# A graph network on one core: two of three layers gather dense tiles of 128 edges, and their products run over pairs of tile and block

## The diff under test

- Layers 1 and 2 gather the edges as they lie, in 1664 full tiles (416 groups), by straight-line code on GpSimd with row numbers kept in `rowi`, into a ring of 32 tiles (8 groups). SyncE frees and reports ring places.
- Products still run in 440 groups of 4, now over pairs of tile and block: a tile that crosses a block boundary is used by two pairs, and lanes outside the block get a zero in the one-hot. ScalarE copies the four tiles of a group out of the ring into `staged`, from which TensorE reads; in layer 1 the copy of the table part out of PSUM moves from ScalarE to VectorE, and its store from SyncE's queue to ScalarE's.
- Layer 0 keeps its 1760 gathers and its buffers, with the pairs as its tiles.
- A stage between the message network and the accumulators builds the pair tables `loc`, `row`, `typ`, `maps`, `rowi`, `frees` from the sorted edges. The message network's ScalarE no longer keeps the first three.
- The lane numbers that the one-hots are compared with are read from PSUM (`lanes`), and layer 0's `node` one-hot is built by four instructions and not by one.
- The 128 spare records behind the edges name different rows.

The core of the diff (the path for unsorted edges, constants and renamed semaphores left out):

```diff
+        RB = 2 * DEEP
+        RT = RB * G
+        LEAD = RB // 2
+        assert TE % (RB * G) == 0
...
+        def window_values(e, lane, g, most):
+
+            _, values = nc.values_load_multi_w_load_instructions(
+                maps[lane:lane + 1, bass.ds(g * G, G)], engines=[e.engine], min_val=0, max_val=most,
+                skip_runtime_bounds_check_because="the places are multiples of a tile within this range")
...
+                    e.iota(tail[:, ROW:ROW + 1], [[1, 1]], base=0, channel_multiplier=R,
+                           allow_small_or_imprecise_dtypes=True).then_inc(s_spread, 1)
...
-                    e.wait_ge(s_tail, 1)
-                    e.memset(tail[:, ROW:ROW + 1], 0.0).then_inc(s_tail, 1)
...
-                            tiles = bass.ds(g1 * G, G)
-                            e.wait_ge(s_loc, g1 + 1)
-                            e.wait_ge(s_typ, g1 + 1)
-                            e.wait_ge(s_late, g1 + 1)
-                            settle(e)
-                            e.activation(loc[:, tiles], here[h1][:, :], ACT.Copy)
-                            e.activation(row[:, tiles], late[h1][:, :, ROW - WORDS], ACT.Copy)
-                            e.activation(typ[:, tiles], kind[h1][:, :], ACT.Copy).then_inc(s_tab, 1)
...
+        clear(counted[MARK:])
+
+        rowi = sb("rowi", [P, TE], I32)
+        parts = sb("parts", [P, GROUPS, 3], I32)
+        frees = sb("frees", [1, TE // G], I32)
...
+            def pieces(e, field, signal):
+
+                for j in range(T // CH):
+                    clear_window(e, px[j][:, :])
+                    for n in range(NCH):
+                        lo, hi = max(n * P, j * CH), min(n * P + SPAN, (j + 1) * CH)
+                        if lo < hi:
+                            mm = e.matmul(px[j][:, lo - j * CH:hi - j * CH], field[:, n, :], hot[:, n, lo - n * P:hi - n * P],
+                                          start=False, stop=True, skip_group_check=True)
+                    mm.then_inc(signal, 1)
...
+                    with e.Else():
+                        for n, a in enumerate((dst, src, edge_type)):
+                            e.dma_start(ints[:, n, 0:NCH - 1, :], a[0:(NCH - 1) * P * P].rearrange("(c t l) -> t c l", t=P, l=P))\
+                             .then_inc(s_in, 16)
...
+                    e.memset(ends[:, NB - 1:NB], float(E))
+                    then_wait(e.tensor_scalar(ends[:, 0:NB - 1], starts[:, 0, 1:NB], AHEAD, None, ALU.add))
+                    then_wait(e.tensor_copy(endi[:, :], ends[:, :]))
+                    then_wait(e.tensor_scalar(endi[:, :], endi[:, :], 7, None, ALU.arith_shift_right))
+                    then_wait(e.tensor_copy(ends[:, :], endi[:, :]))
+                    then_wait(e.tensor_tensor(lasts[:, :], ends[:, :], iota[:, 1:NB + 1], ALU.add))
...
+                    for j in range(T // CH):
+                        cols = slice(j * CH, (j + 1) * CH)
+                        e.wait_ge(s_blk, j + 1)
+                        then_wait(e.tensor_scalar(blk_d[:, cols], px[j][:, :], float(NB - 1), float(P), ALU.min, ALU.mult))
+                        slot = blk_d[0:32, cols].rearrange("p (g k) -> p g k", k=G)
+                        then_wait(e.tensor_tensor(maps[0:32, cols].rearrange("p (g k) -> p g k", k=G), slot,
+                                                  slot[:, :, 0:1].broadcast_to([32, CH // G, G]), ALU.subtract))
+                        e.tensor_scalar(maps[0:1, cols], px[j][0:1, :], float(NB - 1), float(R), ALU.min, ALU.mult)
+                        e.scalar_tensor_tensor(out=tileof[:, cols], in0=blk_d[:, cols], scalar=-1.0 / P, in1=iotat[:, cols],
+                                               op0=ALU.mult, op1=ALU.add).then_inc(s_used, 1)
+                    e.wait_ge(s_used, T // CH)
+                    for n in range(NCH):
+                        wide = min(SPAN, T - n * P)
+                        ins = e.tensor_scalar(hot[:, n, 0:wide], tileof[:, n * P:n * P + wide], tiles[:, n:n + 1], None, ALU.is_equal)
+                    ins.then_inc(s_hot, 1)
...
+                    then_wait(e.tensor_copy(tilei[:, :], tileof[:, :]))
+                    then_wait(e.tensor_scalar(parts[:, :, 2], tilei[:, :].rearrange("p (g k) -> p g k", k=G)[:, :, G - 1], 2, None,
+                                              ALU.arith_shift_right))
+                    e.tensor_scalar(parts[:, :, 2], parts[:, :, 2], 1.0, None, ALU.add)
+                    then_wait(e.tensor_scalar(tilei[:, :], tilei[:, :], int(math.log2(RT)), None, ALU.arith_shift_right))
+                    then_wait(e.tensor_copy(turns[:, :], tilei[:, :]))
+                    then_wait(e.scalar_tensor_tensor(out=turns[:, :], in0=turns[:, :], scalar=-float(RT), in1=tileof[:, :],
+                                                     op0=ALU.mult, op1=ALU.add))
+                    e.tensor_scalar(maps[32:64, :], turns[32:64, :], float(P), None, ALU.mult)
+                    e.wait_ge(s_free, 1)
+                    then_wait(e.tensor_scalar(freei[:, :], pf[0:1, :], float(G - 1), None, ALU.add))
+                    then_wait(e.tensor_scalar(freei[:, :], freei[:, :], 2, None, ALU.arith_shift_right))
+                    then_wait(e.tensor_copy(freef[:, :], freei[:, :]))
+                    then_wait(e.scalar_tensor_tensor(out=freef[:, :], in0=freef[:, :], scalar=1.0, in1=iotat[0:1, 0:TE // G],
+                                                     op0=ALU.add, op1=ALU.add))
+                    e.tensor_scalar(frees[:, :], freef[:, :], float(GROUPS), None, ALU.min)
+                    for j in range(T // CH):
+                        cols = slice(j * CH, (j + 1) * CH)
+                        e.wait_ge(s_dst, j + 1)
+                        e.tensor_tensor(loc[:, cols], px[j][:, :], blk_d[:, cols], ALU.subtract).then_inc(s_loc, 1)
...
+                @block.tensor
+                def _(e):
+                    e.wait_ge(s_past, 1)
+                    for j in range(T // CH):
+                        e.matmul(px[j][:, :], onesb[0:NB, :], past[0:NB, j * CH:(j + 1) * CH], start=True, stop=True).then_inc(s_blk, 1)
+                    e.wait_ge(s_past, 2)
+                    e.matmul(pf[:, :], onesb[0:NB - 1, :], done[0:NB - 1, :], start=True, stop=True).then_inc(s_free, 1)
+                    e.wait_ge(s_used, T // CH)
+                    e.wait_ge(s_hot, 1)
+                    e.wait_ge(s_fld, 1)
+                    pieces(e, dstf, s_dst)
+                    e.wait_ge(s_fld, 2)
+                    for n in range(0, NCH, G):
+                        h = n // G % 2
+                        wait(e, s_rowi, n // G - 1)
+                        for k in range(min(G, NCH - n)):
+                            mm = e.transpose(pt[h][:, k, :], rowf[:, n + k, :], identf[:, :])
+                        mm.then_inc(s_row, 1)
+                    e.wait_ge(s_fld, 3)
+                    e.wait_ge(s_loc, T // CH)
+                    pieces(e, typf, s_typ)
+                    e.wait_ge(s_typd, T // CH)
+                    pieces(e, rowf, s_pair)
...
+                if dense:
+                    ring = sb("ring", [P, RT * P], c=c)
+                    staged = [blk_s[:, h * G * P:(h + 1) * G * P].rearrange("p (k f) -> p k f", k=G) for h in range(2)]
+                    s_landed, s_free, s_staged = sem("tiles_landed", c), sem("buffers_free", c), sem("rows_staged", c)
+                else:
+                    idx = [sb(f"idx{b}", [P, 2 * G], I32, c) for b in range(4)]
+                    got = [sb(f"got{b}", [P, G, P], c=c) for b in range(DEEP)]
+                hotw = [blk_d[:, h * G * P:(h + 1) * G * P].rearrange("p (k n) -> p k n", k=G) for h in range(2)]
...
+                lanes = psum("lanes", [P, P], c=c)
+                s_lanes = sem("lanes_set", c)
...
+                        def tile_group(j, i, b):
+                            if not (isinstance(j, int) and j < RB - LEAD):
+                                pairs_done = e.value_load(frees[0:1, bass.ds(j + LEAD - RB, 1)], min_val=1, max_val=GROUPS)
+                                e.wait_ge(s_prod, pairs_done + G0)
+                                e.sem_inc(s_free, 1)
+                            e.wait_ge(s_got[b], (16 * G) * (i + 1))
+                            e.sem_inc(s_landed, 1)
...
+                            if not dense:
+                                wait(e, s_st[0], 16 * (g - 1))
+                                e.activation(yst[h][:, :], ps_y[h][:, :], ACT.Copy).then_inc(s_ya, 1)
                             wait(e, s_root, g)
                             settle(e)
-                            e.activation(anext[:, bass.ds(m * P + quarter * NR, NR)], ps_r[h][:, :], ACT.Identity,
+                            e.activation(anext[:, bass.ds(m * P + quarter * NR, NR)], ps_r[h % len(ps_r)][:, :], ACT.Identity,
                                          bias=bl[:, 0:1]).then_inc(s_root, 1)
+                            if dense:
```

(115 more changed lines are left out.)

126 lines of the change are left out of this document (117 added, 9 removed).

## What the kernel has to compute

```python
def _fast_rgcn_layer(x, src, tgt, edge_type, W_r, root_r, bias_r):
    N, d = x.shape
    R = W_r.shape[0]          # 16 relations
    seg = tgt * R + edge_type
    msg = x[src]
    agg = jax.ops.segment_sum(msg, seg, num_segments=N * R).reshape(N, R, d)
    cnt = jax.ops.segment_sum(jnp.ones_like(edge_type, dtype=x.dtype), seg, num_segments=N * R).reshape(N, R, 1)
    agg = agg / jnp.clip(cnt, 1.0, None)
    out = jnp.einsum('nrd,rdo->no', agg, W_r)
    out = out + x @ root_r + bias_r
    return out
...
edge_index = jnp.stack([src, dst])
h = jnp.maximum(_layernorm(x, axis=-1), 0.0)
x = x + _L0_gnn_ref(h, edge_attr_20, edge_weight, src, dst, ...)
h = jnp.maximum(_layernorm(x, axis=-1), 0.0)
x = x + _L1_gnn_ref(edge_index, edge_type_16, h, L1_gnn_W, L1_gnn_root, L1_gnn_bias)   # three such layers, ReLU between
```

## Baseline

| | |
|---|---|
| time, median of 3 runs | 10703.91 us (10701.33 to 10704.11) |
| the profiled execution, its own time | 10699.42 us |
| its span in the trace | 10697.7 us |
| granted TensorE clock, mean | 0.767 |
| PE busy | 7913.1 us (74%) |
| DVE busy | 5956.7 us (56%) |
| ACT busy | 3710.7 us (35%) |
| POOL busy | 7001.0 us (65%) |

### Its profile

The page is one execution under the profiler, slowest core; times in us unless marked ns, Lnnn a source line. Parts: engine busy times, 40 slices in busy tenths (PEclk is TensorE's granted clock), DMA queues, the critical chain, the costliest instruction groups (busy, mean ns, idle before and its releaser), DMA issues. The chain is left out here.

```text
span 10697.7 us, 240672 instructions
## 1 busy us (share of the span) xinstructions
PE 7913.1 (74%) x43300; PEld 5363.9 (50%) x43301; DVE 5956.7 (56%) x17970; ACT 3710.7 (35%) x11494; POOL 7001.0 (65%) x7295
## 2 busy tenths in 40 slices
PE   2688889888899977777777677777777455555554
PEld 2567667666676445555555444444444333333333
DVE  6877778777897566666666433333333233333332
ACT  4688888888101433333333222222222000000000
POOL 3577777777100057777777577777777577777775
PEclk7799999999999988888888777777777555555555
DMA  7533333332577744444444544444444422221225
GB/s 206 149 75 75 75 75 76 75 75 71 142 188 206 282 134 103 102 102 103 102 102 102 87 106 104 104 105 104 105 104 102 56 52 52 52 52 52 52 52 84
DMA packets 1044477, 1083.81 MB, mean 101 GB/s; under 512 B 470715, under 2 KB 801016, under 8 KB 1031603
## 3 DMA queue, kind: packets, MB, share of 16 engines
q0 software_dynamic: 225280, 456.18, 21.2%
q1 hardware_dynamic: 687892, 559.67, 17.8%
q10 hardware_dynamic: 131231, 67.13, 2.5%
HBM read 566.94 MB, written 521.79 MB: 102 GB/s over the span
## 5 line engine op out<-in xcount | busy, mean ns | idle before, releaser
L1861 POOL DMA_INDIRECT got<-relation_products,idx x5280 | 5057.3, 958 | 1811.4 <-issue 1420.0
L1969 PE MATMUL ps_a<-hotw,got 128*128 128x128 f32 x10560 | 2253.7, 380 | 1913.0 <-DMA got<-relation_products,idx 1643.8
L1969 PEld LDWEIGHTS ps_a<-hotw,got 128*128 128x128 f32 x10560 | 1915.0, 272 | 2426.3 <-issue 2426.3
L1167 POOL DMA_INDIRECT messages_by_src_block<-msg,pos x1760 | 1735.0, 986 | 617.0 <-issue 529.8
L1884 DVE TENSOR_TENSOR acc<-acc,ps_a 128x512 f32 x880 | 604.4, 687 | 1922.5 <-PE ps_a L1969 1917.5
L1958 PE MATMUL ps_y<-wl,hT 128*128 x1760 | 1405.6, 893 | 0.0
L1884 DVE TENSOR_TENSOR acc_odd<-acc_odd,ps_a 128x512 f32 x440 | 302.6, 688 | 1485.5 <-PE ps_a L1969 1478.4
L1875 DVE TENSOR_SCALAR hotw<-iota,loc,wgt 128x128 f32<-128x128 f32 x3520 | 987.2, 363 | 12.0 <-PEq L185 12.0
L1804 ACT ACTIVATE idx<-row 128x8 int32 (+1 forms) x666 | 138.4, 208 | 2176.1 <-PE ps_a L1969 2162.0
L237 PE MATMUL ps_a<-zerob,onesb 1*128 1x512 bf16 x1760 | 814.8, 463 | 94.7 <-issue 69.9
L1823 ACT ACTIVATE yst<-ps_y 128x512 f32<-128x512 f32 x880 | 525.4, 597 | 830.9 <-PE ps_y L1958 585.1
(11 more groups left out here) (261 smaller groups left out, 13388.7 us busy)
## 6 DMA issues: line engine op xcount, KB each, us to landing
relation_products<-yst SPq DMA_DIRECT2D x880, 256.0 KB
relation_products<-yst SPq DMA_DIRECT2D x100, 1024.0 KB, 4.0
got<-relation_products,idx POOLq DMA_INDIRECT x5280, 2.5
rec<-edges_by_dst_block SPq DMA_DIRECT2D x1760, 33.5 KB
msg<-messages_by_src_block SPq DMA_DIRECT2D x880, 64.5 KB, 2.0
msg<-messages_by_src_block ACTq DMA_DIRECT2D x880, 64.5 KB, 2.0
edges_by_dst_block<-rec SPq DMA_DIRECT2D x103, 536.0 KB, 3.6
messages_by_src_block<-msg,pos POOLq DMA_INDIRECT x1760
```

The source lines that it names most:

```text
L1167: e.indirect_dma_start(out=msgs, out_offset=bass.IndirectOffsetOnAxis(ap=pos[h][:, k:k + 1], axis=0), in_=msg[h][:, k, :], in_offset=None, ...
L1861: e.indirect_dma_start(out=got[b % DEEP][:, k, :], out_offset=None, in_=yrows, in_offset=bass.IndirectOffsetOnAxis(ap=idx[b // 2][:, at:at ...
L1969: mm = e.matmul(ps_a[h][:, bass.ds(slot[k], P)], got[b][:, k, :], hotw[h][:, k, :], start=False, stop=True, skip_group_check=True)
```

## A guess before measuring

The prediction took GpSimd's gather issue to bound all three layers. From 10704 us it took 240 for gathers left out and 50 for shorter ones, added 90 for the new stage: 10504, predicted as 10505 us, range 10430 to 10640.

## Timing with the edit

New time over old: 1.0335, so slower.

| | before | after |
|---|---|---|
| time, median of 3 runs | 10703.91 us | 11062.17 us (11057.91 to 11066.19) |
| ratio, 95% interval | | 1.0335 (1.0312 to 1.0359) |
| span of the profiled execution | 10697.7 us | 11056.0 us |

The account below looks back on a forecast made before the run.

Parts of the forecast that it names:

- GpSimd sets the pace in all three layers, so a gather left out is worth its 1.25 us: Layers 1 and 2: 96 gathers left out of each, 192 x 1.25 = 240 us saved, all on the path.
- 50 us from shorter gathers, by the lane numbers in PSUM: All layers: VectorE no longer reading lane numbers from SBUF takes 10 ns off each of 5088 gathers, an estimated 50 us.
- 90 us for the new stage, 40 of them for three passes of products: Ahead of layer 0: three passes of some 17 fp32 products, 40 us; with VectorE's chain, loads and barriers 90 us added.
- What is added inside the layers stays hidden: Layers: a product group gets 4.7 us in place of 5.0; ScalarE's tile copies (1.2 us a group) and TensorE still fit.
- If it turns out slower, then by ScalarE's longer list of work in layer 1, 10,890 us: Layer 1: ScalarE's in-order list couples with TensorE's, a group takes 5.6 us, the layer 2464 not 2080; slower's chance 0.11.
- The sum, 10704 - 240 - 50 + 90: Whole kernel: old time less gathers left out, less shorter gathers, plus the new stage, giving 10504 us.

Follow-up runs that it names:

- the mended kernel: The changed kernel with the limit of the flag `behind` one block lower and the table's last two blocks redone between layers: 10372.17 us, ratio 0.9669.

## Looking back

### Why the prediction was wrong: the work between the layers was not in its sum

The main cause of the slower time is a branch that the change does not touch. Each layer makes the next layer's table alongside, one part a group, and a flag computed at run time says whether these parts reach block 96. In the kernel before they did, and between layers one block of 98 was made. With pairs of tile and block the last block begins within group 436 of 440 and not with group 424, the count ends at 386 of 388, and the kernel makes all 98 blocks again ahead of layers 1 and 2. GpSimd idles 378 and 381 us there in place of 35 and 36. With the flag's limit one block lower and two blocks redone, the changed kernel took 10372.2 us in place of 11062.2; with only the flag forced on in the kernel before, that one took 11433.2 us in place of 10724.0. The first moved by 690 us and the second by 709, and the two holes had grown by 687.

Point by point:

- *GpSimd sets the pace in all three layers, so a gather left out is worth its 1.25 us.* Right. With 192 gathers more in layers 1 and 2, and without the ring and the staging copies, the mended kernel took 238.6 us more, for the 240 forecast.
- *50 us from shorter gathers, by the lane numbers in PSUM.* The direction was right, but not the size, and this cause was only part of it. Lane numbers in SBUF again cost 34 us, not 50. In the traces shorter gathers gave some 73 us in all, 56 of them in layer 0. Most of layer 0's gain (23 of 32 ns a gather) came from building `node` by four instructions in place of one: one instruction again took the gather from 952 to 975 ns, and the kernel some 50 us longer. The prediction had not asked what that edit does for GpSimd.
- *90 us for the new stage, 40 of them for three passes of products.* Too high: layer 0 starts 60 us later, and the three passes kept TensorE busy for 25 us (busy time is the first number behind the bar):

```profile
L1231 PE MATMUL px<-hot,dstf 128*128 128x225 f32 (+11 forms) x36 | 9.5, 430 | 0.0
L1231 PE MATMUL px<-hot,typf 128*128 128x225 f32 (+11 forms) x36 | 9.3, 422 | 0.0
...
L1231 PE MATMUL px<-hot,rowf 128*128 128x225 f32 (+11 forms) x36 | 6.5, 326 | 0.0
```

- *What is added inside the layers stays hidden.* Right. In layers 1 and 2 of the changed kernel GpSimd waited for no engine between its first and last gather, only 506.8 us of issue in each.
- *If it turns out slower, then by ScalarE's longer list of work in layer 1, 10,890 us.* It did not happen: layer 1's gathers took 2077 us for the 2080 of the forecast. That the time did end above the old one is not this mechanism's doing.
- *The sum, 10704 - 240 - 50 + 90.* This is the step that failed: it lacks the term of the boundaries between layers, 343 + 344 = 687 us in the traces. The sum took the work at a layer's boundary as given. The 1760 places of before were 1707 tiles and 53 empty ones, and the forecast counted those only as gathers saved. They were also the slack in which the last parts of the next table were made.

With the boundaries mended the rest of the sum can be read. The kernel took 10372 us, 352 under the kernel before, run beside it (10724), where the sum without the missing term gives 200. The traces of the kernels before and after show where the surplus comes from. The new stage cost 60 us for 90. Layer 0's gathers gained 81 us where 18 had been put for them: 56 by shorter building (1717.7 to 1661.7 us) and 25 of idle time. Layers 1 and 2 gained 156 and 152 us for 137 each: 120 for the 96 gathers left out, 8 and 10 for shorter ones (17 forecast), and 28 and 22 us of waiting. In the mended kernel the two waits between the layers are also 15 us shorter than in the kernel before.

The 25, 28 and 22 us, some 75 in all, are a second term that the prediction lacked, and it too lay in the 53 empty tiles at the end of the old layout. All 128 lanes of such a tile name row 0. In layer 2 of the kernel before, the time from issue to landing was as follows, where the trace tells it, which is for half of the gathers (least, median, longest; first the 1707 tiles with edges, then the 53 empty ones, from 10543.7 us on):

```profile
DMA to landing us min/median/max: 2.4/2.5/3.1
...
DMA to landing us min/median/max: 3.7/14.4/19.9
```

The buffers then come free late, and GpSimd waits near the end of layers 0 and 1:

```profile
6076.96 1.44 POOL L1861 DMA_INDIRECT got<-relation_products,idx  x1 [17.75 <-PE ps_a L1969]
...
8356.45 0.94 POOL L1861 DMA_INDIRECT got<-relation_products,idx  x1 [23.36 <-ACT idx L1804]
```

Of the 35.7 us for which GpSimd waited for TensorE in layer 0 between 4200 and 6100 us, 27 fall in the last 16 gathers. In layer 2 the last products wait as well: from the last gather to the end of the span it took 82.8 us before and 66.2 us after, 17 of the 22. The changed kernel has two empty places, and its spare records name different rows. Which of the two removes the late landings, no run keeps apart; leaving out gathers is not what does it, because the kernel that gathers 1760 pairs in every layer has none either (2.7 us at most in its layer 2) and is 113 us faster than the kernel before.

### What to carry to other kernels

When a layout gets denser, look for what lived in its slack: any count, limit or flag that is worked out from the layout at run time, and both of its branches, with the price of the one that did not run. A branch that shows in the profile with a count of one block in 98 is one comparison away from a count of 98; it belongs among the rivals of every change of the tables that feed it. Where one engine's issue rate sets the pace, its gathers are worth their number times their period, and the other engines' added work is free until they fill that period, as long as it does not lengthen a gather itself. Padding is not free where its gathers all name one row: look at how long they take to land.

### What the runs showed of the hardware

- A VectorE instruction that compares two SBUF operands (128x512, 686 ns in the kernel before) lengthened the gathers that GpSimd was building: mean 952 to 975 ns over layer 0. In the trace of the kernel before one that overlaps it took 1.19 us in place of 0.94:

```profile
5005.49 0.68 DVE L1893 TENSOR_TENSOR node<-iota,loc 128x512 bf16<-128x512 f32 x1
...
5005.80 1.19 POOL L1861 DMA_INDIRECT got<-relation_products,idx  x1 [0.30 <-issue]
```

  The Trainium skill, page "SBUF — State Buffer", section "Who interferes with whom", says that a VectorE instruction with two SBUF inputs contends with a GpSimd instruction that reads SBUF; the indices of this kernel's gathers lie in SBUF, and this case agrees. The same section infers that such an instruction does not hold up the building of descriptors; a gather, which also reads its indices, became 23 ns longer here, and the measurement decides.
- One operand of a 128x128 fp32 `tensor_scalar` in PSUM took it from 341 to 401 ns and the gathers from 952 to 944 ns in layer 0 and from 950 to 943 ns in layers 1 and 2. The Trainium skill, page "VectorE: DVE Perf Modes", section "Why PSUM operands drop a tier", says that fp32 with an operand in PSUM runs at the single rate; the direction agrees. Where GpSimd sets the pace, the slower VectorE instruction was the better one.
- Gathers in which all 128 lanes name row 0 landed 3.7 to 19.9 us after their issue, later and later as they followed each other, and those of the same layer with edges in them 2.4 to 3.1 us. That the common row is the reason was not tested by itself.
- 3328 gathers in straight-line code on GpSimd showed gaps of no more than 0.3 us, and 1013.6 us of issue in all: 0.305 us a gather, as in a loop.
- TensorE's granted clock was 0.73 in layer 1 and 0.51 in layer 2, where it was busy 0.81 and 0.53 of the time, and 0.97 and 0.98 in the two rebuilds, where it was busy 0.96 of the time, almost the whole way at its level of 2.4 GHz. A rebuild is bounded by it: 378 us for 98 blocks, 3.9 us a block, at a clock that leaves nothing to gain.
